# Twelve more strips of the third user group by half-size products, and the last group's dense stage between them

## The chip, the cores and the metric

The kernel runs on one core of a Trainium2 chip. The metric is the device time of one execution in microseconds, lower is better. Engines are called TensorE (PE), VectorE (DVE), ScalarE (ACT), POOL (GpSimd) and SP (the queue that issues most transfers).

## The reference, cut to what matters

A recommender's forward pass for 2048 users, 12500 items and a hidden size of 512, in float32:

```python
mask = (sequence_ids != 0)[..., None]                    # 200 ids a user
pooled = where(mask, emb[sequence_ids - 1], 0).sum(1) / max(mask.sum(1), 1)
user_rep = pooled @ W_rec.T + b_rec
retrieved = emb[retrieved_indices].mean(1)               # 50 rows a user
gate = sigmoid(concat([user_rep, retrieved]) @ gate_W.T + gate_b)
fused = gate * user_rep + (1 - gate) * retrieved
logits = fused @ proj_W.T + proj_b                       # 2048 x 12500
```

The last product, the logits, is the part that the change is about.

## The kernel before, in words

Users come in four groups of 512 (g = 0 to 3), items in 25 strips of 500. Every float32 operand is split into a high and a low float16 half, scaled by a power of two, and a product is three matmuls: high by high, high by low, low by high. "High" is made by ScalarE, "low" by VectorE out of the source and the high half.

First come the pooled embeddings, by counts (passes of TensorE over the table). Meanwhile POOL gathers the retrieved rows, two by an "add batch", and VectorE adds them up (`add_batch`, L935). Each block of 128 users has its sum stored to DRAM (L725); `load_ret` (L774) loads the four blocks of a group back.

Then a list of steps, `STEPS`, orders the rest by hand. A step is a block of 128 users by one strip: twelve matmuls of 500 columns (L1768), moved out by VectorE two at a time with scale and bias (L1232, L1237). Steps 0 to 199 are groups 0 and 1 over all 25 strips; steps 200 to 271 are group 2 over 18 strips, four steps each. `LAST` is 272. A strip's load, its high half (L1495) and its low half (L981) run some steps ahead.

The dense stage of a group (`dense_step`, `dense_parts`, `dense_scales`) is cut into pieces that are hung on numbered steps in the table `LOGITS`: four user products, four transposes of the retrieved rows (`TURN`, L1684), four gate products (`GATE`, L1666), and between them squares, sums, scales, high and low halves, two `mix` ops (L951, L954), then the sums of quarters of the users (`PAIR_SUMS`) and their high and low halves (`high_users` L1412, `low_users` L1051). Each engine meets a step's number in its own program and does its share there, in order, waiting on semaphores. The adds of the retrieved rows are spread over steps 5 to `ADDS_END` in proportion to TensorE's work. `dense_piece` alternates between two PSUM banks.

What is left is made by half-size products (Strassen's scheme in Winograd's form): a unit is one group by one strip, in seven products of 12 matmuls of 250 columns (L1798). Before, 7 strips are made for groups 2 and 3 (two units on one strip), then 18 strips for group 3 alone: 32 units. Unit u's products are spread over three rounds; a round runs product 1 of unit u, 4 of u-2, 2, 7 and 3 of u-1, 6 and 5 of u. Products 1 and 5 start from a bank seeded with the bias (`seed_first` L1440, `seed_fifth` L1452); products 1, 6 and 5 are copied (L1459, L1466, L1473) and the other products are laid on top of them or on the copies.

A strip for a unit needs four pieces (`high_piece` L1426, `low_piece` L1070): quarters of the strip and sums of quarters, which POOL makes (`sum_items`, L826 to L831). Piece 0 (500 elements a partition, for product 1) of the next strip is made in the last round of a strip, with pieces 1 and 2. The strip buffer, pieces, copies and output rows have two, two, two and three sets. VectorE's order in a round is: low piece 2 of this strip, the moves of products 2 and 7 of the unit before (L1078, L1084), low piece 0 of the next strip, the move of product 3 (L1090), low piece 3 of this one, low piece 1 of the next. ScalarE's order is: copies of products 5 and 1, the move of product 4 (L1478), the seeds of product 5 and of the next unit's product 1, high piece 3 of this strip, high pieces 0, 1 and 2 of the next, the copy of product 6. Each engine runs its program in order; SP loads the strips and stores the units, in order too.

## Time and profile before

| | |
|---|---|
| three runs | 2118.14, 2116.57, 2115.53 us, median 2116.57 |
| the profiled execution | 2117.28 us, span 2115.2 us |
| TensorE busy | 2033.9 us, 96% of the span |
| VectorE, POOL, ScalarE busy | 1593.9, 1290.1, 972.4 us |
| mean granted TensorE clock | 0.969 |

The span runs from the first to the last instruction; the rest of the execution lies around it. The granted clock is given as a share of full speed. Busy shares are means over stages with different limits, so they are read by stage.

### The profile page before, as it was taken

What the parts mean: (1) busy time and instruction counts of PE and PEld (TensorE: products, weight loads), DVE (VectorE), ACT (ScalarE), POOL (GpSimd) and SP (SyncE); (2) the same over time, 40 slices, a digit from 0 to 9 for tenths busy, and PEclk for the clock granted to TensorE, in tenths of its full rate; (3) what the DMA queues carried; (4) which work ended last, traced back from release to release, by engine and by line L of the source; (5) the groups of instructions that cost most, each with busy time, mean ns of one, the idle gap of its engine ahead of it and who ended that gap; (6) DMA issues with size and microseconds to landing.
All of it is one profiled execution on the core that took longest, in us unless ns stands there. A gap on an engine that the chain in (4) does not pass through costs nothing.

```text
span 2115.2 us, 35102 instructions
## 1 busy us (share of the span) xinstructions
PE 2033.9 (96%) x13874; PEld 1174.8 (56%) x13874; DVE 1593.9 (75%) x1644; ACT 972.4 (46%) x1274; POOL 1290.1 (61%) x955
## 2 busy tenths in 40 slices
PE   5679999999999999999999999999999999999999
PEld 4555555555555555444444444444444444699998
DVE  8999999788878887454577777787877754656876
ACT  6866677444544545434321111232221131566886
POOL 6674651888678874756547777777777100434774
PEclk7559999999999999999999999999999999999999
DMA  9999997999899997979669999897989954655776
GB/s 315 334 235 299 285 324 258 310 259 243 244 267 257 247 308 248 330 221 343 223 236 356 331 326 329 301 316 256 336 288 348 312 200 143 207 187 184 255 262 210
DMA packets 217745, 578.06 MB, mean 273 GB/s; under 512 B 21616, under 2 KB 116592, under 8 KB 214256
## 3 DMA queue, kind: packets, MB, share of 16 engines
q1 hardware_dynamic: 103232, 287.00, 39.4%
q0 software_dynamic: 77632, 218.16, 36.6%
q10 hardware_dynamic: 36720, 70.66, 9.0%
q8 instruction: 113, 1.85, 0.3%
q14 instruction: 48, 0.39, 0.0%
HBM read 439.25 MB, written 136.48 MB: 272 GB/s over the span
## 4 chain that ended last, share of the span: by engine, by line
PE 78%; DVE 7%; POOL 7%; ACT 3%; issue 2%; DMA 2%; DVEq 2%; ACTq 0%; POOLq 0%; SPq 0%
PE banks_ps L1768 30%; PE banks_ps L1654 22%; PE banks_ps L1798 13%; PE banks_ps L1636 6%; PE banks_ps L1666 5%; POOL gathered L742 4%; POOL gathered L720 3%; ACT counts L1294 2%; DVE row_hots L890 2%; DVE keys L892 2%; DMA counts<-pool_dram 1%; ACT counts L1288 1%; DMA gathered<-emb,ret_rows 0%; DMA row_hots<-ret_dram 0%; PE banks_ps L1684 0%
## 5 line engine op out<-in xcount | busy, mean ns | idle before, releaser
L720 POOL DMA_INDIRECT gathered<-emb,ret_rows x460 | 568.4, 1236 | 261.6 <-issue 125.6
L1654 PE MATMUL banks_ps<-mid,ring 128*128 128x512 f16 x3136 | 725.2, 379 | 1.7 <-ACT mid L1312 1.7
L1768 PE MATMUL banks_ps<-counts,keys 128*128 128x500 f16 x2400 | 513.6, 375 | 0.0
L1654 PEld LDWEIGHTS banks_ps<-mid,ring 128*128 128x128 f16 x3136 | 292.4, 98 | 307.4 <-issue 4.2
L742 POOL DMA_INDIRECT gathered<-emb,ret_rows x184 | 347.9, 1891 | 130.1 <-ACT ring L1302 57.7
L1768 PEld LDWEIGHTS banks_ps<-counts,keys 128*128 128x128 f16 x2400 | 232.4, 98 | 271.9 <-issue 3.9
L890 DVE TENSOR_TENSOR row_hots<-pair_columns,keys 128x2048 f16<-128x2048 f16 x256 | 312.7, 1222 | 74.9 <-PE banks_ps L1636 73.5
L1636 PE MATMUL banks_ps<-keys,row_hots 128*128 128x98 f16 x4096 | 282.9, 225 | 67.6 <-DVE keys L892 52.6
L1636 PEld LDWEIGHTS banks_ps<-keys,row_hots 128*128 128x128 f16 x4096 | 252.6, 107 | 146.6 <-DVE keys L892 57.6
L1288 ACT ACTIVATE counts<-banks_ps 128x392 uint8<-128x392 f32 x512 | 236.6, 491 | 193.2 <-PE banks_ps L1636 192.7
L1312 ACT ACTIVATE mid<-counts 128x1024 f16<-128x1024 uint8 x196 | 205.9, 1054 | 161.3 <-PE banks_ps L1654 160.7
L892 DVE TENSOR_TENSOR keys<-pair_columns,keys 128x1568 f16<-128x1568 f16 x256 | 248.0, 969 | 0.0
L1232 DVE SCALAR_TENSOR_TENSOR ring<-banks_ps,out_scale,counts 128x1000 f32<-128x1000 f32 x108 | 135.7, 1257 | 136.5 <-PE banks_ps L1768 135.3
L935 DVE TENSOR_TENSOR gathered<-gathered 128x1024 f32<-128x1024 f32 x159 | 194.8, 1225 | 55.9 <-PE banks_ps L1654 36.9
L1798 PE MATMUL banks_ps<-counts,keys 128*128 128x250 f16 x2100 | 228.0, 269 | 0.0
L1798 PEld LDWEIGHTS banks_ps<-counts,keys 128*128 128x128 f16 x2100 | 203.1, 97 | 21.6
L1495 ACT ACTIVATE counts<-counts,strip_scale 128x2000 f16<-128x2000 f32 x43 | 84.2, 1959 | 224.8 <-issue 103.3
L1768 PE MATMUL banks_ps<-counts,mid 128*128 128x500 f16 x864 | 184.4, 374 | 1.5 <-DVE counts L981 1.5
L720 POOL DMA_INDIRECT counts<-emb,ret_rows x108 | 124.2, 1150 | 45.8 <-issue 29.6
L816 POOL TENSOR_TENSOR gathered<-gathered 128x250 f32<-128x250 f32 x25 | 23.2, 928 | 206.6 <-DMA gathered<-proj_b 142.9
L1768 PEld LDWEIGHTS banks_ps<-counts,mid 128*128 128x128 f16 x864 | 83.9, 97 | 98.9 <-DVE counts L981 2.3
L1486 ACT ACTIVATE counts<-counts 128x2000 f32<-128x2000 f32 x25 | 46.7, 1868 | 151.3 <-PE banks_ps L1768 151.3
(168 smaller groups left out, 1802.2 us busy)
## 6 DMA issues: line engine op xcount, KB each, us to landing
ring<-emb_parts SPq DMA_DIRECT2D x147, 512.0 KB, 6.1
counts<-proj_t SPq DMA_DIRECT2D x68, 1000.0 KB, 6.4
logits<-ring ACTq DMA_DIRECT2D x68, 1000.0 KB, 6.9
logits<-ring SPq DMA_DIRECT2D x31, 1000.0 KB, 7.9
counts<-emb SPq DMA_DIRECT2D x14, 1792.0 KB, 10.6
emb_parts<-ring SPq DMA_DIRECT2D x49, 512.0 KB, 6.8
mid<-emb SPq DMA_DIRECT2D x46, 512.0 KB, 8.2
counts<-proj_b SPq DMA_DIRECT2D x43, 250.0 KB, 5.4
```

Source lines behind the costliest of these rows:

```text
L720: pool.indirect_dma_start(slots[group][:, a], None, source, column(block, r * SLOT + a))\
L742: pool.indirect_dma_start(to, None, source, column(block, n), compute_op=ALU.add).then_inc(landed, 16)
L890: dve.tensor_tensor(row_hots[:, n % 2], cols.broadcast_to((P, 8, P, 2)), rk.broadcast_to((P, 8, P, 2)), ALU.is_equal)
L892: dve.tensor_tensor(chunk_hots[:, n % 2], cols[:, :, 0:NQ].broadcast_to((P, 8, NQ, 2)), ck.broadcast_to((P, 8, NQ, 2)), ALU.is_equal).then ...
L935: dve.tensor_tensor(slots[total], slots[total], slots[more], ALU.add).then_inc(added, 1)
L1232: dve.scalar_tensor_tensor(rows[:, r % ROW_SLOTS, v - 1:v + 1], banks_ps[:, first:first + 2, 0:W], one, both, ALU.mult, ALU.add).then_inc( ...
L1288: act.activation(counts_v[:, g % 2, :, k * QUAD:(k + 1) * QUAD], count_ps[:, q % COUNT_BANKS, 0:QUAD * NQ].rearrange("p (u c) -> p c u", u ...
L1312: act.activation(cvt[:, p % CVT], counts_v[:, g % 2, 2 * i:2 * i + 2], ACT.Copy).then_inc(cvt_made, 1)
L1636: last = pe.matmul(to, row_hots[:, slot, pair * 2 + part, :, v], chunk_hots[:, slot, pair * 2 + part, :, v], start=(part == 0), stop=(part ...
L1654: last = pe.matmul(pooled_ps[:, m], ring_v[:, p % RING, c, part, m * P:(m + 1) * P], cvt[:, p % CVT, c], start=(i == 0 and c == 0 and part ...
L1768: last = pe.matmul(banks_ps[:, logit_bank(n), 0:W], users(f, k), strip_parts[:, t % 2, w, k, :], start=(k == 0 and at == 0), stop=(k == KH ...
L1798: last = pe.matmul(to, users_of[g][:, f, USERS_OF[p], m, u * P:(u + 1) * P], items_of(s, w, p, m), start=(p == 2 and m == 0 and at == 0), ...
```

## The change

Group 2 is made in classic steps for 6 strips only (`ALONE`), not 18, so that `LAST` is 224. Then follow 9 units of group 2 alone (`SINGLE`), one strip each, then 10 strips with units of groups 2 and 3, then 15 strips for group 3 alone: 44 units. The strip loads fall from 68 to 65.

The dense stage of group 3 is hung on earlier step numbers: transposes 214 to 217 (from 232 to 235), gate products 229 to 235 (from 247 to 253), the rest likewise 18 earlier. Step numbers from 224 on don't exist as classic steps any more; they are now places among the products, one after every second product: on TensorE in the list of products, on VectorE and ScalarE at the places in a round that `dense_steps` gives. The user products of group 3 stay at steps 176 to 182. The last add moves from step 222 to 210.

Further: group 3's dense pieces use one bank (`dense_bank`) and each waits for the move of the one before; product 2 uses one bank in place of two; `scale_last` is done for group 2 at step 218 and for group 3 behind its last `low_users`; pieces, copies, bias and three gather slots have other places in SBUF; the first bias load waits for the 48th widened pair of the last pass, not the 36th; load times of the first two pieces and seeds move by some steps; the scratch memory for the descriptors of POOL's transfers is set to 8192 bytes.

```diff
-    3: dict(pool=173, pieces=(176, 178, 180, 182, 232, 233, 234, 235, 247, 249, 251, 253),
-            square=237, sum=239, high=241, low=243, diff=246, mix=257, fsum=263, flow=265),
+    3: dict(pool=173, pieces=(176, 178, 180, 182, 214, 215, 216, 217, 229, 231, 233, 235), square=219, sum=221, high=223,
+            low=225, diff=228, mix=239, fsum=245, flow=247),
 }
 WEIGHTS = dict(sum=1, high=(3, 3, 4), low=(3, 3, 4))
-MIXED = 18
-PAIR_SUMS = {149: (2, 0), 150: (2, 1), 259: (3, 0), 260: (3, 1)}
-PAIR_LOWS = {154: (2, 0), 155: (2, 1), 156: (2, 3), 157: (2, 2), 265: (3, 0), 266: (3, 1), 267: (3, 2)}
+ALONE = 6
+SINGLE = 9
+PAIR_SUMS = {149: (2, 0), 150: (2, 1), 241: (3, 0), 242: (3, 1)}
+PAIR_LOWS = {154: (2, 0), 155: (2, 1), 156: (2, 3), 157: (2, 2), 247: (3, 0), 248: (3, 1), 249: (3, 2)}
 STRIPS = dict(square=(34, 36), sum=(36, 38), high=(38, 41), low=(41, 44))
 ADDS_PASS = (0, 28, 56, 114)
-ADDS_END = 222
+ADDS_END = 210
...
     NS, W = pl.strips, pl.width
     GROUP_BLOCKS = G // P
-    PLAIN = NS + MIXED
-    TURNS = PLAIN + NS
+    PLAIN = NS + ALONE
+    both = NS - ALONE
+    NL = both + ALONE + SINGLE
+    TURNS = PLAIN + NL
...
     HW = W // 2
-    UNITS = [(g, s) for s in range(NS - MIXED) for g in (2, 3)] + [(3, s) for s in range(NS - MIXED, NS)]
+    UNITS = [(2, s) for s in range(SINGLE)] + [(g, s) for s in range(SINGLE, both) for g in (2, 3)]
+    UNITS += [(3, s) for s in range(both, NL)]
     NU = len(UNITS)
-    first_unit = {s: min(u for u, unit in enumerate(UNITS) if unit[1] == s) for s in range(NS)}
-    last_unit = {s: max(u for u, unit in enumerate(UNITS) if unit[1] == s) for s in range(NS)}
-    PRODUCTS = []
+    first_unit = {s: min(u for u, unit in enumerate(UNITS) if unit[1] == s) for s in range(NL)}
+    last_unit = {s: max(u for u, unit in enumerate(UNITS) if unit[1] == s) for s in range(NL)}
+    PRODUCTS, begun_by = [], []
     for u in range(NU + 2):
+        begun_by.append(len(PRODUCTS))
         PRODUCTS += [(p, u - late) for p, late in ((1, 0), (4, 2), (2, 1), (7, 1), (3, 1), (6, 0), (5, 0))
                      if 0 <= u - late < NU]
+    begun_by.append(len(PRODUCTS))
     made_by = {product: n + 1 for n, product in enumerate(PRODUCTS)}
     USERS_OF = {1: 0, 2: 1, 3: 6, 4: 2, 5: 3, 6: 4, 7: 5}
...
     def strip_of(s):
         return (PLAIN + s) % NS
+
+    def dense_steps(u, first, last):
+
+        places = range(begun_by[u] + first, min(begun_by[u] + last + 1, begun_by[u + 1] - 1))
+        return [LAST + n // 2 - 1 for n in places if n > 0 and n % 2 == 0]
     def ended(t):
...
         def last_bank(p, k):
             if p in (1, 6, 7, 4):
-                return (KH + 1, KH + 2, LAST % BANKS)[k % 3]
-            return (LAST + (1 + k % 2 if p in (5, 3) else KH - k % 2)) % BANKS
+                return (KH + 2, (LAST + 4) % BANKS, LAST % BANKS)[k % 3]
+            return (LAST + (1 + k % 2 if p in (5, 3) else 3)) % BANKS
+
+        def dense_bank(g, s):
+
+            return dense_ps[s % 2 if g < 3 else 0]
         last_scale = recip[:, 0:4 * NS].rearrange("p (g a n) -> p g a n", g=2, a=2)
...
                         sum_users(PAIR_SUMS[at][1])
                     if at in PAIR_LOWS:
                         low_users(*PAIR_LOWS[at])
+                        if PAIR_LOWS[at] == (3, 2):
+                            scale_last(3)
             def dense_scales(at, places):
                 if places is PASS and WEIGHTS["sum"] == at:
...
                     scale_out(t + 1)
                     dve.drain()
                 if n == LAST - 6:
-                    scale_last()
+                    scale_last(2)
+                if n == LAST - 4:
                     low_piece(0, 0)
-                if n == LAST - 3:
+                if n == LAST - 2:
                     low_piece(0, 1)
             for u in range(NU + 1):
-                s = UNITS[u][1] if u < NU else NS
-                begins, ends = u < NU and first_unit[s] == u, u < NU and last_unit[s] == u and s + 1 < NS
+                s = UNITS[u][1] if u < NU else NL
+                begins, ends = u < NU and first_unit[s] == u, u < NU and last_unit[s] == u and s + 1 < NL
                 if begins:
                     low_piece(s, 2)
                 if u > 0:
                     move_upper_left(u - 1)
                     move_lower_right(u - 1)
+                for at in dense_steps(u, -1, 3):
+                    dense_scales(at, LOGITS)
+                    dense_parts(at, LOGITS)
                 if ends:
                     low_piece(s + 1, 0)
                 if u > 0:
                     move_upper_right(u - 1)
+                for at in dense_steps(u, 4, 5):
+                    dense_scales(at, LOGITS)
+                    dense_parts(at, LOGITS)
                 if begins:
                     low_piece(s, 3)
...
                 else:
                     act.wait_ge(strip_scaled, NS)
-                    act.wait_ge(dense_moved, 12 * NG)
+                    act.wait_ge(raw_in, 16 * NG)
+                    act.wait_ge(logits_made, LAST - 4 if k == 0 else LAST)
                 act.activation(shaped_piece(k, 0, q), piece_source(k, q), ACT.Copy, scale=strip_scale[:, c:c + 1])\
                     .then_inc(piece_high[q], 1)
...
             def seed_first(k):
-                if k < 2:
-                    act.wait_ge(last_scaled, 1)
+                act.wait_ge(last_scaled, UNITS[k][0] - 1)
+                if k == 0:
+                    act.wait_ge(dense_moved, 12 * (NG - 1))
+                elif k == 1:
+                    act.wait_ge(logits_moved, LAST - 4)
                 elif k == 2:
                     act.wait_ge(logits_moved, LAST)
                 else:
...
                     high_strip(strip_steps["high"][n])
                 if n >= ROWS + 2 and n % ROWS == 2:
                     store_rows(n // ROWS - 1)
-                if n == LAST - 6:
+                if n == LAST - 4:
                     high_piece(0, 0)
                     seed_first(0)
-                if n == LAST - 5:
+                if n == LAST - 3:
                     high_piece(0, 2)
-                if n == LAST - 3:
+                if n == LAST - 2:
                     high_piece(0, 1)
             for u in range(NU + 2):
-                s = UNITS[u][1] if u < NU else NS
-                begins, ends = u < NU and first_unit[s] == u, u < NU and last_unit[s] == u and s + 1 < NS
+                s = UNITS[u][1] if u < NU else NL
+                begins, ends = u < NU and first_unit[s] == u, u < NU and last_unit[s] == u and s + 1 < NL
                 if 0 < u <= NU:
                     copy_fifth(u - 1)
                 if u < NU:
                     store_rows(LAST // ROWS - 1)
                 if u >= 2:
                     move_lower_left(u - 2)
+                for at in dense_steps(u, -1, 1):
+                    dense_step(at, LOGITS)
                 if u < NU:
                     seed_fifth(u)
                 if u + 1 < NU:
                     seed_first(u + 1)
+                for at in dense_steps(u, 2, 3):
+                    dense_step(at, LOGITS)
                 if u == 0:
                     copy_sixth(u)
                 if begins:
                     high_piece(s + 1, 0)
                     high_piece(s + 1, 1)
                     high_piece(s + 1, 2)
+                for at in dense_steps(u, 4, 5):
+                    dense_step(at, LOGITS)
                 if 0 < u < NU:
                     copy_sixth(u)
                 if u == NU:
...
             def dense_piece(g, s):
                 z = 12 * g + s
                 kind, m = ORDER[g][s]
-                to = dense_ps[s % 2]
-                if z >= 2:
+                to = dense_bank(g, s)
+                if g == NG - 1:
+                    pe.wait_ge(dense_moved, z)
+                elif z >= 2:
                     pe.wait_ge(dense_moved, z - 1)
                 if kind == USER:
...
                     pe.wait_ge(fifth_seeded, k + 1)
                 elif p == 3:
                     pe.wait_ge(fifth_copied, k + 1)
-                elif k < 2:
+                elif k == 0:
                     pe.wait_ge(logits_moved, LAST)
                 else:
-                    pe.wait_ge(upper_left, k - 1)
+                    pe.wait_ge(upper_left, k)
                 pe.wait_ge(piece_low[q], s + 1)
                 for u in range(2):
                     to = banks_ps[:, last_bank(p, k), u * HW:(u + 1) * HW]
...
                 if n in strip_steps["sum"]:
                     sum_strip(strip_steps["sum"][n])
                 dense_step(n, LOGITS)
-            for p, k in PRODUCTS[1:]:
+            for n, (p, k) in enumerate(PRODUCTS[1:], 2):
                 make_product(p, k)
+                if n % 2 == 0:
+                    dense_step(LAST + n // 2 - 1, LOGITS)
...
     }
-    nc = bacc.Bacc("TRN2", target_bir_lowering=False, num_devices=1)
+    nc = bacc.Bacc("TRN2", target_bir_lowering=False, num_devices=1, dynamic_dma_scratch_size=8192)
```

## Rows read from the trace of the kernel before

**Rows 1.** The page, its first line.

```profile
span 2115.2 us, 35102 instructions
```

**Rows 2.** The chain of waits, 1700 to 2116: start us, us, what.

```profile
1773.45 10.15 PE banks_ps L1768 x48
...
1825.10 283.88 PE banks_ps L1798 x2652
```

**Rows 3.** Windows: us, busy us of each engine, PEclk, DMA share, GB/s.

```profile
1773.45:1825.10 51.65, 48.68 (x243) 23.02 (x240) 35.56 (x38) 16.87 (x16) 12.91 (x9) 1.00 0.61 207
2000.00:2050.00 50.00, 50.00 (x470) 45.20 (x469) 39.45 (x41) 42.01 (x56) 38.80 (x28) 1.00 0.81 262
```

**Rows 4.** Timeline of POOL, 1560 to 1722: start us, us, what.

```profile
1649.80 0.95 POOL L720 DMA_INDIRECT counts<-emb,ret_rows  x1 [0.30 <-issue]
1676.93 0.58 POOL L725 DMA_DIRECT2D ret_dram<-gathered  x1 [26.18 <-DVE gathered L938]
1681.31 0.56 POOL L774 DMA_DIRECT2D row_hots<-ret_dram  x1 [3.80 <-DMA ret_dram<-gathered]
```

**Rows 5.** DMA issues, 1676 to 1700: KB each, us to landing.

```profile
row_hots<-ret_dram POOLq DMA_DIRECT2D x1, 1024.0 KB, 6.2
```

**Rows 6.** Timeline of TensorE, 1450 to 1500 and 1670 to 1712.

```profile
1486.56 0.16 PE L1744 MATMUL banks_ps<-strip_sq,ones_f 128*128 128x1 bf16 x1 [2.94 <-DVEq L961]
...
1697.57 0.60 PE L1684 MATMUL banks_ps<-identity,row_hots 128*128 128x128 f32 x4
```

**Rows 7.** Windows of 2 us, 1484 to 1496, columns as in Rows 3.

```profile
1486.00:1488.00 2.00, 1.44 (x5) 0.62 (x6) 1.82 (x4) 1.77 (x3) 1.70 (x2) 0.50 0.83 171
...
1492.00:1494.00 2.00, 2.00 (x10) 0.90 (x9) 2.00 (x3) 1.13 (x1) 1.09 (x2) 0.86 1.00 342
```

**Rows 8.** Timeline of the entry, 1806 to 1850.

```profile
1824.36 0.68 ACT L1452 ACTIVATE banks_ps<-gathered,recip 128x500 f32<-128x500 f32 x1 [3.39 <-DVE ring L1237]
...
1825.10 1.46 PE L1798 MATMUL banks_ps<-counts,mid 128*128 128x250 f16 x12 [1.02 <-ACT banks_ps L1452]
```

**Rows 9.** Timeline of one round, 1960 to 1982.

```profile
1970.12 1.25 DVE L1070 SCALAR_TENSOR_TENSOR counts<-counts,strip_scale 128x1000 f16<-128x1000 f32 x1
...
1974.30 0.74 DVE L1084 SCALAR_TENSOR_TENSOR ring<-banks_ps,recip,counts 128x500 f32<-128x500 f32 x1 [0.52 <-PE banks_ps L1798]
...
1975.20 0.77 DVE L1070 SCALAR_TENSOR_TENSOR counts<-counts,strip_scale 128x500 f16<-128x500 f32 x1 [0.16 <-ACT counts L1426]
...
1978.14 0.68 ACT L1473 ACTIVATE counts<-banks_ps,recip 128x500 f32<-128x500 f32 x1 [0.37 <-PE banks_ps L1798]
```

**Rows 10.** Groups by form, 1946 to 2090: busy us, mean ns.

```profile
L1070 DVE SCALAR_TENSOR_TENSOR counts<-counts,strip_scale 128x1000 f16<-128x1000 f32 x16 | 26.0, 1626 | 0.0
...
L1070 DVE SCALAR_TENSOR_TENSOR counts<-counts,strip_scale 128x500 f16<-128x500 f32 x16 | 13.7, 854 | 2.4 <-ACT counts L1426 2.4
...
L1426 ACT ACTIVATE counts<-gathered,strip_scale 128x1000 f16<-128x1000 f32 x32 | 35.7, 1117 | 0.0
```

**Rows 11.** Timeline of VectorE and ScalarE, 1773 to 1826.

```profile
1787.62 2.29 DVE L951 TENSOR_TENSOR counts<-counts,row_hots 128x2048 f32<-128x2048 f32 x1
...
1793.63 0.69 DVE L1040 TENSOR_TENSOR row_hots<-counts 128x512 f32<-128x512 f32 x1
...
1801.77 0.16 DVE L1843 TENSOR_SCALAR expo<-banks_ps 128x1 int32<-128x1 int32 x1
...
1810.97 1.95 DVE L1051 SCALAR_TENSOR_TENSOR keys<-counts,fused_scale,keys 128x1024 f16<-128x1024 f32 x2
...
1792.41 1.91 ACT L1370 ACTIVATE counts<-counts 128x2048 f32<-128x2048 f32 x1 [11.81 <-DVE counts L954]
...
1802.74 1.15 ACT L1412 ACTIVATE keys<-counts,fused_scale 128x1024 f16<-128x1024 f32 x1 [6.48 <-DVEq L961]
...
1804.41 1.99 ACT L1412 ACTIVATE keys<-row_hots,fused_scale 128x2048 f16<-128x2048 f32 x1
```

**Rows 12.** Groups of VectorE by form, 1716 to 1740.

```profile
L1026 DVE SCALAR_TENSOR_TENSOR counts<-counts,keys 128x2048 f16<-128x2048 f32 x1 | 2.3, 2342 | 0.0
```

53 lines of the change are left out of this document (27 added, 26 removed).

## The prediction

> **What bounds the kernel now.** I read the page first: the span is 2115.2 us [rows 1]. In the chain of waits the last part is TensorE alone: classic steps, then 2652 half-size matmuls in one piece of 283.88 us without a gap [rows 2]. So from about 1825 us on every microsecond in which TensorE stands still, or that it is spared, shows in the end. Two prices follow from these rows. A classic step of twelve matmuls is 10.15 / 4 = 2.53 us, a strip of one group (four steps) 10.15 us. A half-size unit (seven products of twelve matmuls, 283.88 / 2652 = 0.107 us each) is 84 x 0.107 = 8.99 us, one product 1.285 us.
>
> The windows tell where there is room besides [rows 3]. Between 1773.45 and 1825.10, where the last group's dense stage ends and the half-size products begin, TensorE is busy 48.68 of 51.65 us: 3.0 us of waits. Between 2000 and 2050, where each unit has a strip of its own, it is busy all 50, VectorE 39.45 and ScalarE 42.01: at 8.99 us a unit that leaves VectorE 1.9 us and ScalarE 1.4 us a unit. After the change nine such units come first, and the dense stage of the last group runs in them.
>
> **What the change spares.** Twelve strips of group 2 go from classic to half-size: 12 x (10.15 - 8.99) = 13.9 us. The 3.0 us of waits in the old stage go too; what takes their place is priced below. Together 16.9 us.
>
> **The retrieved rows of the last group.** The last add moves from step 222 to step 210, the four transposes from steps 232 to 235 to steps 214 to 217. Before, the sum's store goes out at 1676.93, the reload behind it at 1681.31 [rows 4]; it lands after 6.2 us [rows 5], at 1687.5, and the first transpose runs at 1697.57 [rows 6]: 10.1 us to spare. The two move together by 6 steps of 2.53 us = 15.2 us. So TensorE stands 5.1 us at step 214. All later steps are queued behind the transpose; VectorE and ScalarE wait for these and lose nothing of their own.
>
> A stop of that length also costs clock. At 1486.56 TensorE had stood 2.94 us [rows 6]; the granted clock was then 0.50, that is 1.2 GHz in place of 2.4, from 1486 to 1492, and 0.86 in the next window [rows 7]: about 3.0 us of full speed lost after the stop. I add 3.0. In the first stretch of [rows 3], with waits up to 1.02 us [rows 8] the clock stayed at 1.00; what a wait between these does, no row shows.
>
> **Room in a round.** In a round TensorE makes product 1 of unit u, 4 of u-2, 2, 7, 3 of u-1, 6 and 5 of u. The next round's first product needs the low half of the next strip's smallest piece. VectorE makes it behind the move of product 7: in one round that move starts at 1974.30, the low piece ends at 1975.97, and the round's last product ends at about 1978.1 [rows 9]. So 2.1 us of extra work ahead of it is free, on VectorE (the new dense steps stand just between the two) and on ScalarE ahead of the high half that it waits for; the rest stops TensorE. Worked the same way, seeds and copies have 3.6 to 4.6 us. Durations: low pieces 0.85 and 1.63 us in the mean (1.25 where it runs freely), a high piece 1.12 [rows 9, 10], a seed or copy 0.68 [rows 8], a move 0.74 [rows 9].
>
> **Entry.** Count from the start of the first product. It ends at 1.3, the last classic step at 3.8. ScalarE first makes the gate's two high halves, 2.0 us each (the size of the 1.99 us row [rows 11]), and has the copy of product 1 at 4.4; then it waits for VectorE's last move, issues a store, and seeds product 5 from 5.95 to 6.65. That is 1.5 us of waits, of the old entry's kind, where the same seed held TensorE for 1.02 us [rows 8]. New is that the second unit needs its own strip: ScalarE still has a seed, a copy, a high piece and the small high piece (0.6 + 0.6 + 1.05 + 0.7), VectorE the low one (0.75). That is 10.35, where product 5 ended at 8.0: **2.4 us.**
>
> **Dense steps in the rounds.** Round 1: VectorE has from 10.35 on three low pieces, two moves, the gate's low halves (2.34 [rows 12] and two of half the size, 4.7) and the next low piece: done at 21.3 to 21.8. TensorE's six products end at 18.05. **3.3 us.** Rounds 2 to 4 hold the four gate products, as many matmuls as before, and the others catch up: no wait. Round 5: the first mix, 2.29 us [rows 11] and two drains, stands ahead of the low piece: 0.3 over. The second ends at 12.25; ScalarE's square (1.91 [rows 11], and a read) waits for it and stands ahead of the copy of product 6, ready at 15.05 where product 7 is due at 13.1: 2.0. The four sums (0.69 each [rows 11]) in round 6: 0.9. Together **3.2 us.** Round 7: ScalarE stands at the users' high halves until VectorE has moved product 7 (5.95 into the round) and made the scale (1.0 from the first small op to ScalarE's start [rows 11]): 7.0. The high halves take 3.65 (1802.74 to 1806.40 [rows 11]) and the seed follows: product 5 starts at 11.35, due at 7.7: 3.6. The next unit's small piece is then ready at 14.4, due at 12.65: 1.75. **5.35 us.** Round 8: VectorE, 14.4 into it, has the low users (1.95 for two [rows 11], 2.34 for the third), the last scales (0.6), and six ops of its own before the low piece: 26.0, due at 23.4. **2.6 us.** Entry and rounds: 1.5 + 2.4 + 3.3 + 3.2 + 5.35 + 2.6 = 18.3 us. Bounds: 0 if the double buffers take all of it up; 30 if the dense ops (20 us on VectorE, 10 on ScalarE) count in full. I take the worked value, since each wait is one of program order.
>
> Two of these waits (3.3 and 3.6) are longer than the 2.94 us behind which the clock fell. After the second VectorE is the later one, so a slower TensorE costs nothing; after the first it costs up to 3.0. I take 2.0.
>
> **At no cost.** Product 2 keeps one bank in place of two and waits for the previous unit's first move, which is done 4.7 us into a round and needed at 11.6: cover 6.9 us, without it the excess. The first bias load waits for the 48th widened pair of the last pass in place of the 36th; covered by the end of the pass, without that one landing, some 6 us as for the reload [rows 5]. The moved buffers cost nothing. The scratch for POOL's descriptors is halved: gathers go out every 0.95 + 0.30 us at best [rows 4], and with a landing of 6 us five are in flight; no row shows a limit. Bounds 0 and the 26 us that POOL stood between its last gather and the last store [rows 4]; I take 0.
>
> **The sum.** -16.9 + 5.1 + 3.0 + 18.3 + 2.0 = +11.5 us. The profiled execution took 2117.28 us, so 2128.8; it lies 0.7 us above the median of the three runs (2116.57): 2128.
>
> **Rivals.** A (faster): the lumps vanish in the buffers. Place: the small low piece at the end of each round; it decides if VectorE has some 5 us before it in place of 2.1. For it: two sets of pieces and copies, and no wait of TensorE in the old single units [rows 3]. Against: the program order above. Then only the late transposes (8.1) and the old entry (1.5) stay: 2116.6 - 16.9 + 9.6 = 2109; without the late transposes 2101.
>
> B: VectorE and POOL slow each other. The 1000-element low piece took 1.63 us in the mean against 1.25 freely [rows 9, 10]; thirteen dense VectorE ops with 0.38 each are 5 us: 2133. The Trainium skill, SBUF — State Buffer, "Who interferes with whom", states it as a lock: a VectorE op with two SBUF inputs and a GpSimd op that reads SBUF don't run together, the later one waits. By that rule the change moves two-input ops to where POOL makes the strip sums and pays the 5 us of this rival; the trace agrees as far as the 1.63 goes.
>
> C: the gathers come late at step 210, wanted 12 steps = 30.4 us earlier. The last went out at 1649.80 and was in some 18 us before its use (the store at 1676.93 less three VectorE ops): up to 12 us late, 2140. Against: POOL stood 26 us at the end [rows 4].
>
> D: the change doesn't do what it says in full: the stops are half as long and the clock holds: 2116.6 - 16.9 + 5.1 + 3 + 9 = 2117, no change.
>
> **How the numbers follow.** Forecast 0.57, A 0.14, B 0.10, C 0.07, D 0.12. A measurement of this kernel can tell about 0.2%, 4.2 us, from no change. Slower: forecast, B and C, 0.74; same: D, 0.12; faster: A, 0.14. The range leaves out the far ends of A and C: 2109 to 2138. The likeliest case alone: 2121 to 2134.
>
> **What would show it.** TensorE waiting some 5 us for the reloaded rows at the first transpose, with the clock at 0.50 behind it; waits of 2 to 4 us ahead of the second and third unit's first product; ScalarE at the users' high halves behind VectorE's scale, with TensorE waiting for a seed; 8.99 us a unit elsewhere. Wrong if TensorE runs without gaps through the first nine units, or if the transposes find their rows there.

## The result and the profile after

The changed kernel takes 2134.4 us in the median of four runs (2130.6 to 2138.5), the kernel before 2116.1: a ratio of 1.0085, 95% interval 1.0066 to 1.0103. Timed a second time it took 2133.4 against 2114.8: 1.0093 (1.0078 to 1.0108). The change makes the kernel 0.9% slower. The forecast was 2128.0 with a range of 2109 to 2138.

The page's first line answers to [rows 1]; the profiled execution took 2137.3 us. The chain's last long piece answers to [rows 2]: at 0.108 us a matmul TensorE runs without a gap to the end. So the waits all lie ahead of 1807.86; behind it stands only the lowered clock of the first 41 matmuls, some 2.9 us (their line is the last one of the timeline below).

```profile
span 2135.6 us, 36345 instructions
```

```profile
1807.86 322.65 PE banks_ps L1835 x2988
```

The waits of TensorE from 1640 on, in groups: us in total, times, longest. Before there were 3.0 us of them [rows 3]; now there are 25.3.

```profile
PE banks_ps L1835 <- DVE counts L1087: 15.6, 6, 5.4
PE banks_ps L1835 <- ACT banks_ps L1482: 4.5, 2, 3.6
PE banks_ps L1722 <- DMA row_hots<-ret_dram: 3.3, 1, 3.3
PE banks_ps L1835 <- ACT copies L1496: 1.6, 1, 1.6
PE banks_ps L1835 <- ACT copies L1489: 0.2, 1, 0.2
```

The same waits in TensorE's timeline (start, us, what; in brackets the wait ahead and its releaser). L1835 is the half-size product, L1722 the transposes, L1087 VectorE's low piece, L1482 ScalarE's seed of product 5, L1496 its copy of product 6. The lines in order: transposes; entry; rounds 1, 5, 6, 6; the seed in round 7; round 8.

```profile
1654.91 0.63 PE L1722 MATMUL banks_ps<-identity,row_hots 128*128 128x128 f32 x4 [3.32 <-DMA row_hots<-ret_dram]
...
1687.28 9.52 PE L1835 MATMUL banks_ps<-counts,mid 128*128 128x250 f16 x72 [2.22 <-DVE counts L1087]
1702.17 6.72 PE L1835 MATMUL banks_ps<-counts,mid 128*128 128x250 f16 x36 [5.37 <-DVE counts L1087]
...
1762.94 4.01 PE L1835 MATMUL banks_ps<-counts,mid 128*128 128x250 f16 x36 [1.22 <-DVE counts L1087]
1768.55 5.32 PE L1835 MATMUL banks_ps<-counts,mid 128*128 128x250 f16 x48 [1.60 <-ACT copies L1496]
...
1776.90 10.76 PE L1835 MATMUL banks_ps<-counts,mid 128*128 128x250 f16 x72 [3.03 <-DVE counts L1087]
1791.28 2.68 PE L1835 MATMUL banks_ps<-counts,mid 128*128 128x250 f16 x12 [3.62 <-ACT banks_ps L1482]
...
1807.86 7.33 PE L1835 MATMUL banks_ps<-counts,mid 128*128 128x250 f16 x41 [3.29 <-DVE counts L1087]
```

Read the lines' lengths too: 72 matmuls behind the 3.03 stop take 10.76 us, 0.149 each, where the gapless part needs 0.108. The windows say why (the number after POOL's busy time is the granted clock): from 1777 to 1782 it is 0.50, 1.2 GHz, and likewise behind round 1's stop, which is shown here. Behind the 3.32 us stop at the transposes it is not; its windows read 1.00.

```profile
1654.00:1656.00 2.00, 1.09 (x7) 0.78 (x8) 0.00 (x0) 0.42 (x1) 0.00 (x0) 1.00 0.95 316
...
1702.00:1704.00 2.00, 1.83 (x10) 1.34 (x10) 2.00 (x4) 0.00 (x0) 0.00 (x0) 0.50 0.00 0
1704.00:1706.00 2.00, 2.00 (x11) 1.48 (x10) 2.00 (x2) 0.68 (x1) 1.93 (x1) 0.50 0.04 8
```

Summed over windows of 1 us from 1646 to 1830, TensorE's busy time times (1 - granted clock) is 12.7 us. The account of the profiled execution: -16.9 spared, +25.3 stops, +12.7 clock = +21.1; measured 2137.3 - 2117.3 = +20.0. (The clock ahead of 1646 is left out here; it is taken up below the table of all runs.)

What VectorE did ahead of round 1's stop, and POOL beside it:

```profile
1693.71 3.02 DVE L1044 SCALAR_TENSOR_TENSOR counts<-counts,keys 128x2048 f16<-128x2048 f32 x1
1696.66 2.26 DVE L1050 SCALAR_TENSOR_TENSOR present<-counts,keys,ret_high_part 128x1024 f16<-128x1024 f32 x1
1698.84 2.17 DVE L1050 SCALAR_TENSOR_TENSOR keys<-counts,keys,ret_high_part 128x1024 f16<-128x1024 f32 x1
1700.93 1.10 DVE L1087 SCALAR_TENSOR_TENSOR counts<-counts,strip_scale 128x500 f16<-128x500 f32 x1
```

```profile
1693.43 1.15 POOL L846 TENSOR_TENSOR gathered<-counts,gathered 128x500 f32<-128x500 f32 x1
1694.54 3.29 POOL L847 TENSOR_TENSOR gathered<-counts 128x500 f32<-128x500 f32 x1
1697.97 1.95 POOL L849 TENSOR_TENSOR gathered<-counts,gathered 128x500 f32<-128x500 f32 x1
```

The first operation took 2.34 us before [rows 12]. From its end on each row ends a little over 1 us after the other engine's last one, about what it takes when it runs freely: POOL's 1694.54 ends at 1697.83, 1.10 behind VectorE's end at 1696.73; VectorE's next ends at 1698.92, 1.09 behind POOL's end. The two engines take turns. The Trainium skill, SBUF — State Buffer, "Who interferes with whom", has a rule for this: a VectorE instruction with two SBUF inputs contends with a GpSimd instruction that reads SBUF, and the contention is an exclusive lock. These rows agree.

### The profile page after: what moved, and what is told of

Same layout as the page of the kernel before. It is cut to its first block, busy times and chain, and to the rows that moved or that the text cites. A ratio compares the mean times of both kernels' runs of the same rounds, so it can differ in the third digit from the quotient of the medians.

```text
span 2135.6 us, 36345 instructions
## 1 busy us (share of the span) xinstructions
PE 2031.5 (95%) x14306; PEld 1221.7 (57%) x14306; DVE 1618.7 (76%) x1663; ACT 1027.3 (48%) x1370; POOL 1332.6 (62%) x1000
## 4 chain that ended last, share of the span: by engine, by line
PE 72%; DVE 10%; POOL 7%; issue 4%; ACT 3%; DMA 3%; DVEq 2%; ACTq 0%; SPq 0%; POOLq 0%
PE banks_ps L1806 23%; PE banks_ps L1690 20%; PE banks_ps L1835 18%; PE banks_ps L1672 5%; PE banks_ps L1702 5%; POOL gathered L760 4%; POOL gathered L738 3%; DVE row_hots L908 2%; ACT counts L1320 2%; DVE keys L910 2%; DMA mid<-emb 1%; DMA counts<-pool_dram 1%; DVE ring L915 1%; DMA row_hots<-ret_dram 1%; DVEq L952 1%
## 5 line engine op out<-in xcount | busy, mean ns | idle before, releaser
L738 POOL DMA_INDIRECT gathered<-emb,ret_rows x460 | 546.1, 1187 | 249.0 <-issue 128.0
L760 POOL DMA_INDIRECT gathered<-emb,ret_rows x184 | 346.3, 1882 | 132.4 <-ACT ring L1328 58.6
L1835 PE MATMUL banks_ps<-counts,keys 128*128 128x250 f16 x2100 | 229.5, 269 | 0.0
L1835 PEld LDWEIGHTS banks_ps<-counts,keys 128*128 128x128 f16 x2100 | 203.2, 97 | 21.5
L1835 PE MATMUL banks_ps<-counts,mid 128*128 128x250 f16 x1596 | 190.3, 280 | 22.0 <-DVE counts L1087 15.6
L1835 PEld LDWEIGHTS banks_ps<-counts,mid 128*128 128x128 f16 x1596 | 160.1, 101 | 47.7 <-issue 17.1
L1251 DVE SCALAR_TENSOR_TENSOR ring<-banks_ps,out_scale,counts 128x1000 f32<-128x1000 f32 x89 | 111.9, 1257 | 86.2 <-PE banks_ps L1806 84.7
L1525 ACT ACTIVATE counts<-counts,strip_scale 128x2000 f16<-128x2000 f32 x31 | 60.8, 1960 | 186.6 <-issue 91.2
L834 POOL TENSOR_TENSOR gathered<-gathered 128x250 f32<-128x250 f32 x34 | 29.0, 854 | 187.9 <-ACT banks_ps L1482 119.1
```

Source lines behind the costliest of these rows:

```text
L738: pool.indirect_dma_start(slots[group][:, a], None, source, column(block, r * SLOT + a))\
L760: pool.indirect_dma_start(to, None, source, column(block, n), compute_op=ALU.add).then_inc(landed, 16)
L1251: dve.scalar_tensor_tensor(rows[:, r % ROW_SLOTS, v - 1:v + 1], banks_ps[:, first:first + 2, 0:W], one, both, ALU.mult, ALU.add).then_inc( ...
L1835: last = pe.matmul(to, users_of[g][:, f, USERS_OF[p], m, u * P:(u + 1) * P], items_of(s, w, p, m), start=(p == 2 and m == 0 and at == 0), ...
```

## The experiments

Theory: the stops are those of the program order (a lump of dense work ahead of a small low piece or a seed), made longer by POOL, and dearer by the clock. Rivals: the lateness is one of VectorE's whole load and order doesn't matter; or the twelve strips spare less than 16.9 us. All times are medians beside runs of the kernel before on the same chip, intervals 95%.

**The adds two steps earlier.**

```diff
-ADDS_END = 210
+ADDS_END = 208
```

> Edit: the last adds of the retrieved rows are due by step 208 in place of 210, nothing else. The changed kernel (2134.4 us) stands 3.3 us at the first transpose for the reloaded rows. If the adds' due step sets that wait, the store and reload come two steps (5.1 us) earlier, the wait is gone, and the time falls by 3.3 us, to 2131; no more, since the granted clock stayed at 1.00 behind the wait. Rival: the gathers, not the due step, set it; then the wait stays at about 3 us and the time at 2134.

2131.2 us, 1.0057 (1.0042 to 1.0071), as the first theory had it. The interval overlaps the changed kernel's, so the time alone would not tell; the trace does. The store left at 1641.11 and the reload at 1644.97, and the wait fell from 3.32 to 0.68 us. The due step sets the wait, not the gathers.

```profile
1653.11 0.63 PE L1722 MATMUL banks_ps<-identity,row_hots 128*128 128x128 f32 x4 [0.68 <-DMA row_hots<-ret_dram]
```

**VectorE's dense operations behind the small low piece.**

```diff
                 for at in dense_steps(u, -1, 3):
                     dense_scales(at, LOGITS)
-                    dense_parts(at, LOGITS)
                 if ends:
                     low_piece(s + 1, 0)
+                for at in dense_steps(u, -1, 3):
+                    dense_parts(at, LOGITS)
```

> Edit: in the rounds of the half-size products VectorE does the dense stage's large operations behind the next strip's small low piece in place of ahead of it (its short scale operations stay where they are). Theory, program order: TensorE stops because the small low piece stands behind the lump; behind it the lump has the slack of the next piece, some 4 us (that piece is wanted by the fourth product of the next round). The stops behind VectorE of 5.4, 1.2, 3.0 and 3.3 us (12.9) shrink to 1 to 5 in sum, and with them 4 to 6 us of lowered clock: 2119 to 2124. Rival, throughput: VectorE simply has more work than the rounds have room, the lateness is carried into the next round, the stops keep their sum within 2 us: 2132 to 2136.

2123.1 us, 1.0024 (1.0015 to 1.0033): inside the first theory's range, and 11 us below the changed kernel. Round 1's stop of 5.37 became 1.18 at the gate. But part of the lateness only moved to ScalarE, which waits for VectorE's later results: the copy of product 6 went from 1.60 to 3.12, the seed from 3.62 to 5.63.

```profile
1701.48 2.75 PE L1703 MATMUL banks_ps<-counts 128*128 128x512 f16 x12 [1.18 <-DVE keys L1050]
1761.42 5.32 PE L1836 MATMUL banks_ps<-counts,mid 128*128 128x250 f16 x48 [3.12 <-ACT copies L1497]
...
1781.69 2.68 PE L1836 MATMUL banks_ps<-counts,mid 128*128 128x250 f16 x12 [5.63 <-ACT banks_ps L1483]
```

**POOL's sums made thin.**

```diff
-                pool.tensor_tensor(sums[:, 1], strip_half(k, 0, 1), strip_half(k, 0, 0), ALU.subtract)
+                n = HW if k < 2 else 16
+                pool.tensor_tensor(sums[:, 1, :, 0:n], strip_half(k, 0, 1)[:, :, 0:n], strip_half(k, 0, 0)[:, :, 0:n],
+                                   ALU.subtract)
...
```

> Edit: from the third strip of the half-size products on, POOL makes its strip sums over 16 of the columns of each half only (the rest of the sums is left out, so those products' results are not the reference's); waits and order stay. Theory, contention: POOL's sums stretch VectorE's operations (2.34 to 3.0 us, 1.28 to 2.2, 1.25 to 2.06). Without them the durations come back, and VectorE's stops of TensorE fall from 13.3 us to about 7 (3.3, 0.3, 0.9, 0 and 2.6 as worked out from undisturbed durations), with 1 to 3 us of clock: 2125 to 2128. Rival, order alone: the durations matter little, the stops keep their size within 1.5 us: 2133 to 2135.

2121.8 us, 1.0021 (1.0011 to 1.0030): further than expected. Two rows that answer to VectorE's first two above, and TensorE's waits for VectorE, which had been 15.6 us in sum:

```profile
1692.76 2.34 DVE L1049 SCALAR_TENSOR_TENSOR counts<-counts,keys 128x2048 f16<-128x2048 f32 x1
1695.02 1.28 DVE L1055 SCALAR_TENSOR_TENSOR present<-counts,keys,ret_high_part 128x1024 f16<-128x1024 f32 x1
```

```profile
PE banks_ps L1840 <- DVE counts L1092: 8.2, 6, 2.8
```

By round the stops are now 2.81, 0.39, 1.85, 0.70, 3.62, 0.44 and 1.65. So 7.4 us of the stops behind VectorE (7.1 of all seven) came from POOL's sums. What is left is near or below the sizes that the prediction worked out from program order with free durations.

**The users' high halves behind ScalarE's seeds and copies.**

```diff
                 if 0 < u < NU:
                     copy_sixth(u)
+                if LOGITS[3]["fsum"] in dense_steps(u, -1, 5):
+                    high_users(3)
...
-PAIR_LOWS = {154: (2, 0), 155: (2, 1), 156: (2, 3), 157: (2, 2), 247: (3, 0), 248: (3, 1), 249: (3, 2)}
+PAIR_LOWS = {154: (2, 0), 155: (2, 1), 156: (2, 3), 157: (2, 2), 248: (3, 0), 251: (3, 1), 252: (3, 2)}
```

> Edit: ScalarE makes the high halves of the last group's users at the end of round 7, behind the copy of product 6, in place of ahead of its seeds; VectorE's three low halves go to rounds 8, 8 (ahead of the third piece) and 9, with the last scales behind the first. Theory, program order: the stop of 3.6 us for the seed and the 0.4 behind it vanish, and with them 2 to 3 us of lowered clock; the stop of 3.3 us in round 8 shrinks to under 1.5, with its clock: 2122 to 2128. Rival: ScalarE has no room for 3.65 us anywhere in a round, so the copies behind come late and the stop moves there in the same size: 2131 to 2136.

2122.8 us, 1.0028 (1.0018 to 1.0038). The 3.6 and the 0.4 are gone, 3.29 became 1.64, and a new stop of 1.21 stands at the first product with the new users. The first row also shows that the same 3.03 us stop can leave the clock alone: 168 matmuls in 18.19 us are 0.108 each.

```profile
1774.99 18.19 PE L1837 MATMUL banks_ps<-counts,mid 128*128 128x250 f16 x168 [3.03 <-DVE counts L1087]
1794.82 9.14 PE L1837 MATMUL banks_ps<-counts,mid 128*128 128x250 f16 x84 [1.64 <-DVE counts L1087]
```

**The dense operations made thin.** Every large operation named in the expectation takes its columns through one helper:

```diff
+        def thin(x, g):
+            if g < 3:
+                return x
+            return x[:, 0:32] if len(x.shape) == 2 else x[:, :, 0:32]
```

> Edit: the last group's large element-wise operations on VectorE and ScalarE (low halves, difference, mix, sums, users' halves, and one of the two squares ahead of them) work on 16 or 32 columns of each row only; the rest is left out, so the last group's results are not the reference's. Order, waits and TensorE's work stay. Theory: the seven stops inside the rounds (5.4, 1.2, 1.6, 3.0, 3.6, 0.4, 3.3: 18.5 us) and the lowered clock behind them (some 10 us) are all the price of these operations; what stays is the wait for the reloaded rows (3.3 to 4.4) and the entry (3.4). From before: 2116.6 - 16.9 + 3.3 + 3.4 + 2 to 3 of clock = 2108 to 2110; from the changed kernel: 2134.4 - 18.5 - 10 + 1 = 2107. Rival: the twelve strips spare less than 13.9 us, or the new single units lose time by themselves; then 2113 or more.

2113.2 us, 0.9985 (0.9976 to 0.9994): faster than before, but 3 to 6 us short of the theory's numbers and at the number of the rival. Its profile tells the two apart: the stops are 12.2 us, of which 5.1 are small ones in the rounds (0.65 to 1.67, the short scale operations and what waits for them), and the clock took 4.3. So the theory's 1 us of remainder was too low; that less was spared, as the rival says, is not seen: -16.9 + 12.2 + 4.3 = -0.4, where -2.9 was measured.

**Work in the stops.**

```diff
+FILL = {9: (44, 44), 44: (24, 48), 50: (28, 48), 58: (26, 48)}
...
             for n, (p, k) in enumerate(PRODUCTS[1:], 2):
+                if n - 1 in FILL:
+                    fill(*FILL[n - 1])
                 make_product(p, k)
```

> Edit: ahead of the four products with the longest stops TensorE makes 44, 24, 28 and 26 half-size matmuls (0.107 us each: 4.7, 2.6, 3.0 and 2.8 us) into an unused bank, a little shorter than the stops of 5.4, 3.0, 3.6 and 3.3 us; nothing waits for them, nothing else changes. Theory: behind these stops the granted clock of 0.50 costs about 11 us by itself, because TensorE stood; with work in them the clock stays at 1.00: 2134.4 - 11 + 1 to 4 (VectorE, no longer behind a slow TensorE, is late in the next round) = 2124 to 2128. Rival: the clock falls for another reason, or VectorE's lateness sets the pace whatever the clock: 2132 to 2136.

2128.2 us, 1.0057 (1.0044 to 1.0070): 13.1 us of useless matmuls make the kernel some 6 us faster. Two windows, behind the second and the third fill, show the clock at 1.00. In the profiled executions 11.1 us of lowered clock are gone, and fills and waits together are 2.6 us longer than the waits were. The rows show where that is.

```profile
1771.00:1779.00 8.00, 7.83 (x74) 7.11 (x75) 6.99 (x12) 1.99 (x3) 6.33 (x5) 1.00 0.43 138
1782.00:1790.00 8.00, 5.71 (x53) 4.94 (x53) 5.12 (x6) 8.00 (x13) 1.82 (x2) 1.00 0.23 88
```

```profile
1699.21 4.01 PE L1836 MATMUL banks_ps<-counts,mid 128*128 128x250 f16 x36 [0.66 <-DVE counts L1088]
...
1757.27 4.01 PE L1836 MATMUL banks_ps<-counts,mid 128*128 128x250 f16 x36 [1.23 <-DVE counts L1088]
...
1771.16 7.87 PE L1836 MATMUL banks_ps<-counts,mid 128*128 128x250 f16 x72 [0.46 <-DVE counts L1088]
...
1782.65 1.46 PE L1836 MATMUL banks_ps<-counts,mid 128*128 128x250 f16 x12 [0.63 <-ACT banks_ps L1483]
...
1799.38 9.15 PE L1836 MATMUL banks_ps<-counts,mid 128*128 128x250 f16 x84 [1.69 <-DVE counts L1088]
```

These rows answer to those of the changed kernel at 1702.17, 1762.94, 1776.90, 1791.28 and 1807.86. From round 1 to round 5 the changed kernel took 60.77 us, with the fill 58.06: behind round 1's stop the lowered clock cost 2.7. From the third row to the fourth it took 14.38, with the fill 11.49: behind the 3.03 us stop it cost 2.9. From the fourth to the fifth it took 16.58, with the fill 16.73: behind the seed's stop it cost nothing, because VectorE was the later one (with the clock kept, the wait of 0.44 grew to 1.66, and the one of 3.29 to 2.8 of fill and 1.69). Behind the last stop 84 matmuls took 11.93, with the fill 9.15: 2.8 again.

**The smaller descriptor scratch in the kernel before.**

```diff
-    nc = bacc.Bacc("TRN2", target_bir_lowering=False, num_devices=1)
+    nc = bacc.Bacc("TRN2", target_bir_lowering=False, num_devices=1, dynamic_dma_scratch_size=8192)
```

> Edit: the kernel before with the smaller scratch for descriptors (8192), nothing else. Theory: no effect within 0.2%, since five gathers in flight are all that the landing of 6 us asks for: 2113 to 2121. Rival: gathers go out later and the adds slip; then 5 us or more slower, and the changed kernel's extra time comes from there in part.

2120.4 us, 1.0016 (1.0007 to 1.0024): within the theory's range, yet 3.4 us, which its "no effect" is not. The steps up to 1773 stand within 0.4 us of [rows 2]; the store is within 0.4 us of [rows 4]. The profiled execution lost its time at the entry. "issue" there hides a wait: VectorE's last low users ended 0.10 us ahead of TensorE's start, and took 3.28 where it took 2.33 before, beside POOL.

```profile
1818.13 3.28 DVE L1051 SCALAR_TENSOR_TENSOR keys<-row_hots,fused_scale,keys 128x2048 f16<-128x2048 f32 x1
```

```profile
1821.51 2.20 PE L1798 MATMUL banks_ps<-counts,mid 128*128 128x250 f16 x12 [3.43 <-issue]
```

Here POOL's second sum began at 1810.69, at 1813.60 in the kernel before. Why the scratch should move it stays open; the later gathers of the rival are not there. The loss lies in the old entry, which the changed kernel doesn't have, so what the scratch costs there no run shows.

**The whole work in another order.** The adds are due by step 206, both edits of order together, and a lump a round:

```diff
-    3: dict(pool=173, pieces=(176, 178, 180, 182, 214, 215, 216, 217, 229, 231, 233, 235), square=219, sum=221, high=223,
-            low=225, diff=228, mix=239, fsum=245, flow=247),
+    3: dict(pool=173, pieces=(176, 178, 180, 182, 214, 215, 216, 217, 231, 233, 235, 237), square=219, sum=221, high=223,
+            low=225, diff=232, mix=240, fsum=246, flow=248),
...
-                        if "low" in place and place["low"] + apart * part == at:
+                        if "low" in place and place["low"] + (3 if g == 3 else apart) * part == at:
```

> Edit: the whole work, in another order. Adds due by step 206; VectorE's large dense operations behind the small low piece; ScalarE's square and users' high halves behind the copy of product 6; the two halves of the second low operation, the difference, the gate pieces (2 steps later), the mix and the users' low halves in rounds of their own, so that a round has one lump of about 2 to 3 us. Theory, program order: stops in the rounds fall from 18.5 to 2 to 4 us, the wait for the rows is gone, the clock is lowered at the entry alone; 2134.4 - 18.5 - 3.3 + 3 - 9 = 2105 to 2109, faster than before. Rival, throughput: VectorE's dense work of some 20 us, stretched by POOL to 26, doesn't fit into the room of 1.9 us a round; 8 to 10 us of stops stay with their clock: 2114 to 2120.

2119.2 us, 1.0013 (1.0004 to 1.0021): the rival's number. The stops in the rounds fell to 9.9 us only, 3.85 of it at the first gate piece, behind the second low half.

```profile
1709.23 4.12 PE L1705 MATMUL banks_ps<-counts 128*128 128x512 f16 x12 [3.85 <-DVE keys L1050]
```

**The stage three steps earlier.** TURN at 211 to 214, square, sum and high at 216, 218 and 220, low at 222, gate pieces at 230 to 236, mix 237, fsum 243.

> Edit: the whole work; as in the spread order, but the last group's stage lies three steps earlier (adds due by step 203, transposes at 211 to 214, ScalarE's gate halves at 220, VectorE's first low half at 222 among the classic steps), so the entry holds no dense work of ScalarE, and the gate pieces stand at least a round behind the last low half. Theory, program order: the stop at the gate (3.9 in the spread order) and the one for the sum of squares (2.0) vanish, the entry's 2.2 shrinks to under 1; stops in all under 5 us, clock lowered at most once: 2119.2 - 3.9 - 2.0 - 1.5 - 4 of clock = 2107 to 2111. Rival, throughput: VectorE's budget is what fails, the stops turn up elsewhere and their sum stays at 8 to 10 us: 2117 to 2120.

2115.9 us, 1.0010 (1.0000 to 1.0021): no difference from before. The stops at the gate and for the sum of squares shrank to 0.16 and 0.92, but the entry kept 2.89 and the sum over the stretch stayed at 13.4 us, now in twelve pieces of up to 2.89 us, with 1.5 us of clock. The sum is the rival's; the time lies below the rival's and above the theory's. The profiled execution, at 2112.4 us, was the fastest of twelve (up to 2121.5), that of the spread order, at 2123.2, the slowest of eleven, and the two orders' intervals overlap: that this order is faster than the spread one, or that its clock holds as a rule, is not shown.

**The changed kernel again.**

> The changed kernel once more, unchanged, beside the other of this call. All theories: 2131 to 2137, stops as in its first profile (25 us in the stretch); the lowered clock behind each stop of 3 us or more may differ from execution to execution, which is what the profile is for.

2133.4 us. Its stops are 27.5 us; the clock took 9.0. This time it fell behind the stop at the transposes (4.41 us): 0.50 in the window.

```profile
1654.00:1656.00 2.00, 2.00 (x8) 0.88 (x7) 0.00 (x0) 0.60 (x1) 0.00 (x0) 0.50 0.54 204
```

**Twelve strips alone.** SINGLE = 12, gate pieces at 232 to 238, low 225, mix 239, fsum 247, sums 248 and 252, low users 255, 259 and 262.

> Edit: the whole work, in the early order (adds due by step 203, transposes at 211 to 214), but twelve strips alone in place of nine, so that VectorE's 20 us of dense work stand over rounds 1 to 12, one operation (1 to 3 us) a round, each behind the small low piece, low users last in rounds 10 to 12; the number of classic steps and of products is the same. Theory, throughput: a round leaves VectorE some 1.9 us, so the early order's small stops (6.3 us in rounds 5 to 8) come from too much work in too few rounds; over twelve they fall under 2 us, and 2115.9 - 5 = 2109 to 2112, faster than before. Rival: the remaining stops come from order within a round or from the extra strips' sums on POOL; then 2114 to 2117.

2113.5 us, 0.9995 (0.9986 to 1.0004): not told apart from before, and the best whole kernel here. Nine us of stops stay behind the entry, each of at most 1.3, where the theory asked for under 2 us in all: more rounds did not remove them, which is the rival's side, though the time lies between the two. From 1755 to 1822, where most of these stops lie, VectorE is busy 64.3 of 67 us and TensorE 59.1: here VectorE has no room left. In the changed kernel, from 1760 to 1808, VectorE is busy 37.7 of 48 us and TensorE 34.8: there VectorE still had room, and order decided.

**Twelve strips alone, POOL's sums thin.**

> Edit: the order with twelve strips alone, and POOL's strip sums over 16 of the columns of each half from the third strip on (the rest of the sums is left out, so those products' results are not the reference's). Theory: what is left of the stops inside the rounds in that order (some 7 us of 12.7 in the stretch) is VectorE and POOL slowing each other; without it they fall under 2 us, the entry's 3.6 us stay, and the time is 2113.5 - 6 = 2106 to 2109. Rival: the rest comes from order and VectorE's load alone: 2112 to 2114.

2103.2 us, 0.9940 (0.9926 to 0.9955): more than the theory asked. From 1755 to 1822 VectorE is now busy 57.2 us and TensorE all 67. Behind the entry TensorE waits only once, 0.16 us:

```profile
PE banks_ps L1843 <- DVE counts L1092: 2.2, 1, 2.2
PE banks_ps L1843 <- ACT banks_ps L1488: 1.3, 1, 1.3
PE banks_ps L1710 <- ACT row_hots L1386: 0.2, 1, 0.2
```

That is where the 16.9 us are: spared, and visible as soon as VectorE has its free durations and the order gives it the slack. It is not a kernel to use, as it leaves out most of POOL's sums. All runs in one account (stops and clock as summed above; the fill counted as 13.1):

| kernel | -16.9 + stops + clock | sum | measured |
|---|---|---|---|
| changed kernel | 25.3 + 12.7 | +21.1 | +18.3 |
| adds two steps earlier | 23.0 + 9.3 | +15.4 | +14.3 |
| dense parts behind | 21.0 + 5.8 | +9.9 | +6.2 |
| thin sums | 18.9 + 4.9 | +6.9 | +4.9 |
| users behind | 20.9 + 6.0 | +10.0 | +5.9 |
| fill | 14.8 + 13.1 + 1.6 | +12.6 | +12.1 |
| thin dense work | 12.2 + 4.3 | -0.4 | -2.9 |
| spread | 13.2 + 7.8 | +4.1 | +3.0 |
| early | 13.4 + 1.5 | -2.0 | +1.1 |
| twelve alone | 12.8 + 1.7 | -2.4 | -2.5 |
| twelve, thin sums | 3.7 + 1.7 | -11.5 | -13.4 |

The left side is of one execution, the right one of medians; they differ by up to 4.1 us, and the kernel before alone spreads over 2111 to 2122. A part of the difference is clock ahead of this stretch. From 170 to 1646 the profiled execution of the kernel before lost 3.0 us to the lowered clock of [rows 7]; of the eleven only three lost any there (adds two steps earlier 3.2, spread 3.0, the last one 1.4). With that counted, and each sum held against its own profiled execution, all eleven agree within 2.4 us: the changed kernel has 18.1 against 20.0, the dense work thin -3.4 against -5.8, the last one -13.1 against -13.6.

## Why the prediction was right or wrong, point by point

The direction was right, and each stop stands where it was put; the time lay inside the range, 6.4 us above the forecast and just past the likeliest case's 2134. Several sizes were not right, and part of the nearness is luck, as said at the end. By step:

- **The spared 16.9.** Right; the account closes with it within 2.4 us in all eleven kernels.
- **Rows of the last group: 5.1 and 3.0 of clock.** The wait is there, 3.32, and 3.54 to 4.41 in six other executions with the same due step. The store left at 1646.58, 30.35 us earlier than before [rows 4], which is the twelve steps; but POOL waited 2.36 us for it in place of 3.80, and the reload landed after 5.26 us in place of 6.2 [rows 5]. The clock did not fall behind it here; in five of the other six it did. The price of 3.0 was read from one row, a stop of 2.94 us behind which the clock fell [rows 6, 7]. The same stop, 2.95 us long, left the clock at 1.00 in the early order and with twelve strips alone: the price is one that such a stop can have and need not.

```profile
1646.58 0.58 POOL L743 DMA_DIRECT2D ret_dram<-gathered  x1 [27.67 <-DVE gathered L956]
1649.52 0.56 POOL L792 DMA_DIRECT2D row_hots<-ret_dram  x1 [2.36 <-DMA ret_dram<-gathered]
```

- **Entry: 1.5 + 2.4.** Right: 0.25 + 0.91 + 2.22 = 3.4. The clock fell behind it, for about 1.6 us, which had no term.
- **Round 1: 3.3.** Missed: 5.37. The term was worked out with the free durations; with POOL thinned it is 2.81. This and rounds 5 and 6 are the two terms most under-sized: POOL's slowing of VectorE had been left to rival B.
- **Rounds 2 to 4: no wait.** Right.
- **Rounds 5 and 6: 3.2.** Missed: 1.22 + 1.60 + 3.03 = 5.9; with POOL thinned 0.39 + 1.85 + 0.70 = 2.9. Order right, durations not.
- **Round 7: 3.6 + 1.75.** The first is exact (3.62, ScalarE standing 4.23 behind VectorE's scale). Of the second 0.44 was seen: TensorE, at half clock, was late itself. With the clock kept by the fill it is 1.66.

```profile
1787.00 1.76 ACT L1438 ACTIVATE keys<-counts,fused_scale 128x1024 f16<-128x1024 f32 x2 [4.23 <-DVEq L979]
...
1790.56 0.66 ACT L1482 ACTIVATE banks_ps<-gathered,recip 128x500 f32<-128x500 f32 x1
```

- **Round 8: 2.6.** 3.29; thinned 1.65.
- **Clock in the product part: 2.0.** Missed most. The step that failed is taking only the stops of 3.3 and 3.6: four stops of 3.03 to 5.37 us each had 0.50 behind them, 12.7 us with the entry's. The next step, "VectorE is the later one, so a slower TensorE costs nothing", held for the stop that it was said of: behind the seed the changed kernel took 16.58 us and with the fill 16.73. What cost time was the clock behind round 1 (2.7, taken as 2.0), behind the second stop of round 6 (2.9, where the prediction had no long stop) and behind round 8 (2.8, where it had one of 2.6 and no clock).
- **The scratch at no cost.** In the kernel before it cost 3.4 us (1.5 to 5.1), by a mechanism that is open; in the changed kernel its cost was not measured.
- **Rivals.** B was set as an alternative, of 5 us, with a chance of 0.10; it came on top of the forecast's own mechanism, with 7.4 us in stops, and its 2133 is the nearest to the measured time. A fails for this order: the lumps did not vanish in the buffers. With twelve strips alone and POOL's sums thin they do. C: the gathers were not late; POOL stood 27.67 us between its last gather and the store. D: the stops were not half as long: 25.3 where 23.4 had been summed.
- **What would show it.** Of the signs, the wait for the reloaded rows came, in the first profile without the clock at 0.50 behind it, and of the waits of 2 to 4 us ahead of the second and third unit the second was 5.37.

Together the stops were summed at 23.4 and measured at 25.3, with errors of both signs (1.8, 0.5 and 1.3 too much at the reload, at the entry and in round 7; 2.1, 2.7 and 0.7 too little in rounds 1, 5 and 6, and 8). That the sum came so near is luck. The clock was summed at 5.0 and measured at 12.7. The second profile has 27.5 and 9.0 at a time of 2133.4: 4.1 us more of stops and 4.0 more of clock than summed, so near the median both weigh the same. Luck on the other side are the 3.0 us of clock ahead of the stretch, which the kernel before lost in the execution that the forecast started from and the changed kernel in neither of its two: 11.5 + 4.1 + 4.0 - 3.0 = 16.6, measured 2133.4 - 2117.3 = 16.1.

## What to carry to other kernels

A saving on the bounding engine is worth what the other engines can take: before moving work into stretches where they have 1.9 us of room a unit, put each operation behind the piece that the next matmul waits for. Price operations with the durations that they have beside their neighbours (2.17 to 3.02 us), not alone (1.28 to 2.34). Price a stop of the bounding engine with the clock behind it, but not where another engine is the later one anyway: behind the seed's stop the lowered clock cost nothing. The 13 us of stops in the early order, in pieces of up to 2.9 us, went with 1.5 us of clock, the 13 us of the spread order, in fewer ones of up to 3.85, with 7.8. As these are a fastest and a slowest execution, whether breaking stops up saves clock is a thing to try and not a result.

## What the runs showed of the hardware

VectorE's two-input operations and POOL's sums take turns when both run back to back: the 128x1024 operation went from 1.28 to 2.26 us, POOL's from about 1.1 to 3.29 (POOL's spans are rough). Thinning POOL's sums alone took 12.6 us off the changed kernel and 10.3 off the best order, clock included.

The same stop does not always cost clock. Behind the 3.03 to 3.04 us in round 6 it fell in two executions and stayed at 1.00 in two. At the transposes it stayed behind 3.32 and 3.57 us, and fell behind 3.54, 3.76, 4.04, 4.36 and 4.41. The Trainium skill, TensorE: Matmul & The Clock Gate, "Part 1: The HAM clock gate", says that the number of slow matmuls at the start of a kernel varies between runs of the same kernel. These rows, in the middle of kernels, agree that it varies: in the changed kernel's two profiles the 3.03 us stop lowered the clock and the 3.04 us one did not.

A wait that the profile calls "issue" can be a semaphore that it doesn't name: 3.43, 2.19 and 1.28 us of "issue" ahead of the first product with new users (the kernel before with the small scratch, the early order, twelve strips alone) ended 0.10 us behind VectorE's last low half each time, for which the kernel has that product wait.
